# Attention scores from K and Q as they are projected: three fp16 products per head on its own rows of the array

### What is the reference?

```python
q = jnp.einsum('bnd,hde->bhne', query, Wq) + bq[None, :, None, :]
k = jnp.einsum('bmd,hde->bhme', key, Wk) + bk[None, :, None, :]
q = q / jnp.sqrt(jnp.asarray(q.shape[-1], q.dtype))
logits = jnp.einsum('bhne,bhme->bhnm', q, k)
logits = logits + -10000000000.0 * (1.0 - mask)
attn = jax.nn.softmax(logits, axis=-1)
```

### What was edited?

K and Q stay in the layout in which the projection leaves them: 128 partitions hold two heads in layer 0 (64 rows each) and four in layer 1 (32 rows each), with the high and the low part in two planes of the free dimension. A chunk of scores is three products over the head's own 64 or 32 rows: high by high, high by low, low by high. In each step the first chunk of unit u and the second chunk of unit u-1 are issued alternately, product by product; neighbouring units are different heads, so these two lie on different row groups and in different banks. A unit's scores are therefore complete one step later, and its transposes and values follow one step later. The scale and the sign of Q go into the weight and the scale of the reduction. Keys and queries are written by one ScalarE and one VectorE instruction per chunk instead of two, or instead of several per tile; the zeroing of Q and GpSimd's copies fall away.

```diff
-        k_parts = sb("k_parts", [P, 2 * T, M], F16)
+        kparts = sb("kparts", [P, 2, T, M], F16)
-        qhi, qlo = sb("qhi", [P, H, S], F16), sb("qlo", [P, H, S], F16)
-        q32 = sb("q32", [P, 2, S])
+        qparts = sb("qparts", [P, 2, T, S], F16)
...
-                    def scores(u):
+                    def score_part(u, c, x):
 
                         h, nt = head_of(u, G), tile_of(u, G)
-                        if u >= 2:
-                            pe.wait_ge(s["ttr_done"], u - 1)
-                        for c in range(2):
-                            o = ps_ring[0:ST, 2 * (u % 2) + c, 0:MC]
-                            q_hi, q_lo = (x[:, h, nt * ST:(nt + 1) * ST] for x in (qhi, qlo))
-                            k = k_parts[:, h // (G // 2), c * MC:(c + 1) * MC]
-                            nc.tensor.matmul(o, q_hi, k, start=True, stop=False)
-                            last = nc.tensor.matmul(o, q_lo, k, start=False, stop=True)
-                        last.then_inc(s["scores_ready"], 1)
+                        j, rows = h // G, slice(h % G * DH, (h % G + 1) * DH)
+                        qx, kx = ((0, 0), (0, 1), (1, 0))[x]
+                        return nc.tensor.matmul(ps_ring[0:ST, 2 * (u % 2) + c, 0:MC],
+                                                qparts[rows, qx, j, nt * ST:(nt + 1) * ST],
+                                                kparts[rows, kx, j, c * MC:(c + 1) * MC],
+                                                start=(x == 0), stop=(x == 2),
+                                                tile_position=(h % G * DH, 0), skip_group_check=True)
+
+                    def scores(step):
+
+                        if 2 <= step < U:
+                            pe.wait_ge(s["ttr_done"], step - 1)
+                        for x in range(3):
+                            if step < U:
+                                score_part(step, 0, x)
+                            if step >= 1:
+                                last = score_part(step - 1, 1, x)
+                        if step >= 1:
+                            last.then_inc(s["scores_ready"], 1)
...
-                        for step in range(U + 2 + PG):
-                            if step < U:
+                        for step in range(U + 3 + PG):
+                            if step <= U:
                                 scores(step)
-                            if 0 <= step - 2 < U:
-                                transposes(step - 2)
-                            g, k = divmod(step - 2 - PG, PG)
+                            if 0 <= step - 3 < U:
+                                transposes(step - 3)
+                            g, k = divmod(step - 3 - PG, PG)
...
+                        elif kind == "query":
+                            nc.scalar.activation(qparts[:, 0, j, :], o[:, 0:S], ACT.Identity, bias=bq[:, j:j + 1])\
+                                .then_inc(s["hi_done"], 1)
                         else:
                             e, c = j // 2, j % 2
-                            for half in range(2):
-                                own = slice(half * P // 2, (half + 1) * P // 2)
-                                last = nc.scalar.activation(k_parts[own, 2 * e + half, c * MC:(c + 1) * MC],
-                                                            o[own, 0:MC], ACT.Identity, bias=bk[own, e:e + 1])
-                            last.then_inc(s["hi_done"], 1)
+                            nc.scalar.activation(kparts[:, 0, e, c * MC:(c + 1) * MC], o[:, 0:MC], ACT.Identity,
+                                                 bias=bk[:, e:e + 1]).then_inc(s["hi_done"], 1)
...
                         if kind == "query":
...
+                            nc.vector.scalar_tensor_tensor(
+                                out=qparts[:, 1, j, :], in0=o[:, 0:S], scalar=bq[:, j:j + 1], in1=qparts[:, 0, j, :],
+                                op0=ALU.add, op1=ALU.subtract).then_inc(s["free_dve"], 1)
                             return
...
-                        copies = 0
-                        for j in range(T):
-                            pool.wait_ge(s["q_lo_done"], j + 1)
-                            for g in range(G):
-                                own, partner = L.rows(g)
-                                if copies:
-                                    pool.wait_ge(s["q_spread"], copies)
-                                nc.gpsimd.tensor_copy(qlo[partner, j * G + g, :], qlo[own, j * G + g, :])\
-                                    .then_inc(s["q_spread"], 1)
-                                copies += 1
```

More of the change, by code:

```diff
@@ L85, in job @@
         return self.jobs.index((kind, j))
-    def rows(self, g):
-        own, partner = g * self.dh, (g * self.dh + P // 2) % P
-        return slice(own, own + self.dh), slice(partner, partner + self.dh)
 def flamingo(nc, a, out):
@@ L186, in attention_layer @@
         gate_out = sb("gate_out", [P, 1])
+        QK_SCALE = WSCALE * WSCALE * DH ** 0.5
         sel = sb("sel", [H, T, P])
-        k_parts = sb("k_parts", [P, 2 * T, M], F16)
+        kparts = sb("kparts", [P, 2, T, M], F16)
         v = sb("v", [P, MT, L.width])
-        qhi, qlo = sb("qhi", [P, H, S], F16), sb("qlo", [P, H, S], F16)
-        q32 = sb("q32", [P, 2, S])
+        qparts = sb("qparts", [P, 2, T, S], F16)
         negmask = sb("negmask", [ST, NT, M])
@@ L206, in attention_layer @@
         if first:
-            stage32 = k_parts[:, :, :].rearrange("p t m -> p (t m)").bitcast(F32)
+            stage32 = kparts[:, :, :, :].rearrange("p x t m -> p (x t m)").bitcast(F32)
         else:
@@ L276, in piece_source, with piece_scale @@
             return piece_bank(c).rearrange("p (t n) -> p t n", t=KT)
+        def piece_scale(c):
+            return -WSCALE if pieces[c][0] == "Wq" else WSCALE
         def piece_bank(c):
@@ L302, in attention_layer @@
                  "x_ready",
-                 "zeroed", "sel_steps", "small", "late_loaded", "scaled", "piece_tr", "piece_hi", "piece_lo",
-                 "next_loaded", "stored", "ring_full", "hi_done", "free_act", "free_dve", "q_spread", "q_hi_done",
-                 "q_lo_done"]
+                 "sel_steps", "small", "late_loaded", "scaled", "piece_tr", "piece_hi", "piece_lo",
+                 "next_loaded", "stored", "ring_full", "hi_done", "free_act", "free_dve"]
         names += [f"piece{i}" for i in range(9)]
@@ L511, in _ @@
                     if attn:
-                        for step in range(U + 2 + PG):
-                            if step < U:
+                        for step in range(U + 3 + PG):
+                            if step <= U:
                                 scores(step)
-                            if 0 <= step - 2 < U:
-                                transposes(step - 2)
-                            g, k = divmod(step - 2 - PG, PG)
+                            if 0 <= step - 3 < U:
+                                transposes(step - 3)
+                            g, k = divmod(step - 3 - PG, PG)
                             if g >= 0:
                                 values(g, k)
-                            if step == U + 3:
+                            if step == U + 4:
                                 reciprocals()
-                            if kv and step in (U, U + 1):
-                                ring_job(step - U)
+                            if kv and step in (U + 1, U + 2):
+                                ring_job(step - U - 1)
                         for kind, j in L.tail:
@@ L564, in high_part @@
                         o = ps_ring[:, r % 4, :]
-                        if kind == "query":
-                            sem, count = freed(jobs, r)
-                            act.wait_ge(s[sem], count)
-                            for g in range(G):
[L570 to L574, removed]
                         act.wait_ge(s["ring_full"], r + 1)
@@ L641, in _ @@
                                     act.wait_ge(s["scaled"], 2)
-                                if i == L.first_jobs.index(("query", 0)):
-                                    act.wait_ge(s["zeroed"], 2)
                                 high_part(i)
@@ L651, in _ @@
                                 last = nc.scalar.activation(piece_of(wh, i, t), piece_source(i, t), ACT.Copy,
-                                                            scale=WSCALE)
+                                                            scale=piece_scale(i))
                             last.then_inc(s["piece_hi"], 1)
@@ L665, in low_part @@
                             return
+                        dve.wait_ge(s["hi_done"], sum(k != "value" for k, _ in jobs[:r + 1]))
                         if kind == "query":
[L667 to L677, removed]
+                            nc.vector.scalar_tensor_tensor(
+                                out=qparts[:, 1, j, :], in0=o[:, 0:S], scalar=bq[:, j:j + 1], in1=qparts[:, 0, j, :],
```

(23 more changed lines are left out.)

### Where does the old version spend its time?

One profiled execution on the slowest core, in us unless ns is written; L12 is line 12 of the kernel. 1 busy time (PEld: TensorE's weight loads), 2 busy tenths in 40 slices (PEclk: granted clock), 3 DMA queues, 4 the chain that ended last, 5 costly groups with the idle time before them and its releaser, 6 DMA issues. The chain is left out here.

```text
span 2695.9 us, 42438 instructions
## 1 busy us (share of the span) xinstructions
PE 2533.8 (94%) x16380; PEld 1700.7 (63%) x16380; DVE 1548.3 (57%) x3198; ACT 1407.6 (52%) x2922; POOL 334.5 (12%) x628
## 2 busy tenths in 40 slices
PE   7899999999999999999987999899998999979999
PEld 4576666766767667676665666666676666644444
DVE  6464554655546555465555766667576675655332
ACT  5554545545446454464544766667566675621000
POOL 2103002030030300302102010101101011020000
PEclk9999999999999999999998999999999999989999
DMA  6000000000000000000202110201102010020001
GB/s 167 22 24 8 15 24 21 24 8 15 24 21 24 8 15 24 16 6 24 77 1 50 48 54 0 54 1 53 35 18 54 1 53 20 27 93 32 32 0 55
DMA packets 50426, 84.02 MB, mean 31 GB/s; under 512 B 8168, under 2 KB 14312, under 8 KB 50288
## 3 DMA queue, kind: packets, MB, share of 16 engines
q1 hardware_dynamic: 44544, 80.31, 10.3%
q10 hardware_dynamic: 5744, 1.61, 0.3%
HBM read 70.90 MB, written 11.01 MB: 30 GB/s over the span
## 5 line engine op out<-in xcount | busy, mean ns | idle before, releaser
L747 DVE CUSTOM_DVE_ANT_0 L_slots<-ps_ring,L_negmask 112x750 f32<-112x750 f32 x512 | 480.1, 939 | 351.2 <-PE ps_ring L397 347.5
L612 ACT ACTIVATE L_slots<-L_slots,L_mins 112x750 f32<-112x750 f32 x512 | 471.1, 920 | 168.6 <-DVE L_mins L747 166.6
L408 PE MATMUL ps_tr<-ident,L_slots 112*125 112x112 f32 x3072 | 425.3, 275 | 1.7 <-ACT L_slots L612 1.6
L408 PEld LDWEIGHTS ps_tr<-ident,L_slots 112*125 112x125 f32 x3072 | 401.2, 190 | 35.0 <-issue 12.2
L396 PE MATMUL ps_ring<-L_k_parts,L_qhi 128*112 128x375 f16 x1024 | 357.5, 350 | 59.1 <-issue 42.4
L422 PE MATMUL ps_pv<-L_ptm,L_v 125*64 125x224 f32 (+1 forms) x3072 | 374.4, 365 | 0.1
L397 PE MATMUL ps_ring<-L_k_parts,L_qlo 128*112 128x375 f16 x1024 | 339.5, 332 | 0.0
L571 ACT ACTIVATE L_qhi<-L_q 64x224 f16<-64x224 f32 (+1 forms) x512 | 198.3, 387 | 269.3 <-DVE L_q L669 264.4
L604 ACT ACTIVATE L_ptm<-ps_tr 125x336 f32<-125x336 f32 x512 | 228.2, 446 | 193.2 <-PE ps_tr L408 191.2
L686 DVE SCALAR_TENSOR_TENSOR L_k_parts<-ps_ring,L_bk,L_k_parts 64x375 f16<-64x375 f32 x384 | 233.8, 609 | 153.3 <-ACT L_k_parts L592 147.8
L759 DVE COPY L_ptm<-ps_tr 125x336 f32<-125x336 f32 x512 | 257.2, 502 | 38.7 <-PE ps_tr L408 38.6
(11 more groups left out here) (160 smaller groups left out, 3462.2 us busy)
## 6 DMA issues: line engine op xcount, KB each, us to landing
L_k_parts<-in_ctx_dram SPq DMA_DIRECT2D x24, 448.0 KB
L_ctx_stage<-in_ctx_dram SPq DMA_DIRECT2D x24, 448.0 KB
arena<-_ffn_expert_weights_dram SPq DMA_DIRECT2D x8, 1024.0 KB, 6.7
x_after<-L_xr SPq DMA_DIRECT2D x16, 448.0 KB, 3.1
L_mask_int<-in_mask_BxSxS_if_dram SPq DMA_DIRECT2D x8, 656.2 KB, 9.3
L_xq<-in_x_dram SPq DMA_DIRECT2D x8, 448.0 KB, 5.2
L_xr<-in_x_dram SPq DMA_DIRECT2D x8, 448.0 KB, 4.6
L_xq<-x_after SPq DMA_DIRECT2D x8, 448.0 KB, 5.6
```

The costliest lines, as they stand in the source:

```text
L408: last = nc.tensor.transpose(ps_tr[0:MP, half, t * ST:(t + 1) * ST], slot(u)[:, m * MP:(m + 1) * MP], ident[0:ST, 0:ST])
L612: nc.scalar.activation(slot(u), slot(u), ACT.Exp, bias=mins[:, u:u + 1], scale=-1.0, accum_out=sums[:, tile_of(u, G), head_of(u, G):head_o ...
L747: nc.vector.tensor_tensor_reduce(out=slot(u).rearrange("p (c n) -> p c n", c=2), in0=ps_ring[0:ST, 2 * (u % 2):2 * (u % 2) + 2, 0:MC], in1 ...
```

### What were the times without the change?

| | before |
|---|---|
| time, median of 3 | 2697.41 us (2696.87 to 2703.93) |
| span of the profiled execution | 2695.9 us |
| TensorE matmul busy | 2533.8 us, 94% |
| TensorE weight load busy | 1700.7 us, 63% |
| VectorE busy | 1548.3 us, 57% |
| ScalarE busy | 1407.6 us, 52% |
| GpSimd busy | 334.5 us, 12% |
| granted TensorE clock | 0.8 of full speed in two of 40 slices of the span, 0.9 or more in the others |

### What was predicted before the run?

TensorE was taken to bound the attention loops, 512 units in all. Score gain 61 us, less 10 for layer 1's wait, plus 18 from projections, less 11 for the extra step: 58 us less, about 2640 us, range 2580 to 2715.

### Faster or slower?

Run time went up by 15.7%.

The changed kernel takes 3123.22 us (median of 4, 3118.88 to 3127.86) against 2699.98 us (2696.87 to 2703.93): 1.157 times as long, 95% interval 1.154 to 1.160. The profiled execution spans 3125.7 us against 2695.9, its mean granted TensorE clock is 0.828 of full speed against 0.971.

A forecast was written before the change was run, and what follows sets the result against it.

The forecast's parts named there:

- Four in 0.68 us is 0.17 each: Attention loops: time per score product of 375 columns, read from layer 0 before and used for the six new products.
- row groups that do not overlap: Rival, attention scores: six products in turn take 1.02 us, 174 us more, less 7; about 2865 us; slower had chance 0.20.
- products on two row groups run together: Attention scores: assumed from column groups, where six value products take 0.97 us with two groups, 0.58 with four.
- The gain of 0.12 us a unit: Attention scores, both layers: 0.56 us against 0.68, times 512 units, about 61 us less.
- one more change of the array's mode: Attention loops: changing the array's mode once more per unit costs 0.05 us, within the scores' 0.56 us.
- 61 us less: Attention loops of both layers: 0.12 us saved on scores, times 512 units.
- The wait for the reduction in layer 1: Layer 1's attention: next scores wait for the score reduction; 0.04 us a unit taken off the gain, 10 us.
- The projections: Outside the loop: of 22.9 us TensorE idle time before the value projections, 18 us counted as saved.
- The start of a batch: Each batch: one more pipeline step with unpaired products, about 0.7 us times 16, 11 us more.

### Why was the prediction wrong?

The forecast was 2640 us, 58 us less; the kernel takes 3123 us, 423 us more.

The main cause: in layer 1's attention TensorE runs at 1.2 GHz in place of 2.4. The clock falls at the start of each batch, where TensorE comes out of idle time (about 5 us in six of layer 1's eight batches, 1.5 us in two) and then waits 2.1 us in the first steps, against 0.6 us at most before. In the kernel before, the clock fell in two of layer 1's batches only, and was back 5 us after their first product; with the changed kernel's products over 32 rows it does not come back there, and all of layer 1's attention, the unchanged transposes and values with it, is done at half clock: 3.55 us a unit in place of 1.93, 101 us a batch in place of 54.5, 375 of the 430 us by which the profiled span grew. It was shown from both sides. With the products in layer 1 read over 64 rows in place of 32, nothing else changed but that each product sums two heads, the kernel took 2820.0 us and the clock rose 9 to 28 us into each batch. With 64 rows for a batch's first 16 units only it took 2822.0 us: 32-row products keep the clock, in the steady steps, once it is up. And with the products untouched but extra work of 128 rows put into the first steps, five of eight batches got their clock back and the time fell to 2966.0 us; the same extra work over 32 rows gave 3185.5 us and no rise.

The step of the prediction that failed: "Four in 0.68 us is 0.17 each" was taken over to the new products as if the clock came with the columns. It was read from rows at 2.4 GHz, and the sum has no term for the clock: it gives layer 1 a unit a little shorter than the 1.93 us of before. At the 1.2 GHz granted there, six products take 1.12 us and a unit 3.55. The case of slower time that the prediction named, row groups that do not overlap, at 2865 us, is not what happened.

Point by point:

- That products on two row groups run together was right: six in 0.62 us at the full clock, not 1.02. The Trainium skill, TensorEngine Tiling (Array Packing), "Key Properties", says that tiles of the array work independently; the trace agrees with its 0.62 us.
- The gain of 0.12 us a unit was mis-sized and turned into a loss. The prediction took the scores at 0.56 us: three pairs of products at 0.17, and 0.05, which no row of before shows, for one more change of the array's mode. The scores got 0.06 us shorter in place of 0.12, and the transposes behind them 0.10 us longer, 0.84 against 0.74. Per unit that is 0.04 us more at full clock (2.36 against 2.32 in layer 0; 1.96 against 1.93 in layer 1 over 64 rows), about 18 us over 512 units in place of 61 us less. The added time stands where the scores pass to the transposes: from the last pair to the first transpose it is 0.25 us in place of 0.16, and from the first transpose to the second 0.20 in place of 0.10, together 0.19 where 0.05 was counted. The same section of the Trainium skill says that changing the tiling mode drains TensorE. The one step that alternates products over 32 rows and over 64 others, in the run with 64 rows for 16 units, agrees: six took 1.75 us there, 0.29 each, none beside another. That the 0.19 us between scores and transposes has the same cause is argued, not shown.
- The wait for the reduction in layer 1, counted as 10 us, is not there where the values run: with layer 1 over 64 rows, at full clock, no idle time stands ahead of the scores. It is there before the values come in, 0.2 us a step at full clock and 1.04 us twice at the start of every batch.
- The projections were counted as 18 us less. The value projections have no idle time left where they had 22.9 us, and up to layer 1's first batch the stretches outside the attention got 30 us shorter in all; 18 of these stand before the first attention, which starts at 97.7 us in place of 115.6. But the stretches behind layer 1's batches got 24 us longer; the last transposes and values run at 1.2 GHz there too, and with layer 1's products over 64 rows these stretches took 27 us less. So all that is outside the attention is only 5.6 us shorter.
- The start of a batch was counted as one step more, 11 us. TensorE's idle time before score products grew by 43 us, from 59.1 to 102.5, some 31 of it by the waits in the first steps. Layer 0's attention takes 61 us more, of which its 0.04 us a unit make some 10; much of the rest is the clock, which is at 1.2 GHz for about 3 to 24 us of a batch in place of 0 to 7. With layer 0 over 32 of its 64 rows the kernel took 3306.9 us: there the clock stayed low for about 20 us in one batch and for the whole 125 us in another.

The Trainium skill, TensorE: Matmul & The Clock Gate, "Part 1: The HAM clock gate", says that the throttled state is the default and that activity releases it, to one of two levels. The stretches agree in the two levels, 0.50 and 1.00, and in that 0.50 lasts until some work lifts it; but TensorE was busy for 96.92 of 99.00 us by the profile and nothing was released. What stays open is why the same extra work lifted the clock in five batches and not in three. In the five the clock had fallen at the first product or up to 0.5 us before it, in the three 1.3 us before it or 0.9 and 2.1 us after it; no run varied this. Open is also whether it is the rows of one product or of those that run together that tell, since every pair of score products over 32 rows filled 64 rows of the array, and whether it is the rows or the array's mode, which goes with them. Open too is why the clock came back late in seven of eight batches of layer 0 with 32-row products, and in none of layer 1; the two loops also differ in their value products. A start without the fall was not tried either, nor was the idle time ahead of a batch tried apart from the waits in its first steps.

### What carries over to other kernels?

Six score products took 0.62 us over 64 rows and over 32: a product over fewer rows saves no time at the same clock, and it may leave TensorE at half of it, which also doubles work that nobody touched. Before cutting the rows of a stage's main products, look at how the stage begins: if TensorE idles before it or waits in its first steps, the products that follow are what must bring the clock back. After such a change, look at the granted clock by stretch before anything else; an unchanged group whose mean duration grew (here the transposes, 275 to 370 ns) says the same.

### What did the runs show of the hardware?

- The clock has a memory: the same loop of 32-row products ran at 1.00 to the batch's end where the clock was up when it came (64 rows for the first 16 units: 2822.0 us), and at 0.50 for the whole 101 us where it was not, with TensorE busy for 96.92 of 99.00 us by the profile.
- Products on different row groups run together without being issued alternately: issued three and three, they took 0.63 us against 0.62.
- Products over 32 rows and over 64 other rows, in turn, did not run together: six took 1.75 us, 0.29 each, where six of one size took 0.62.
- In layer 0, with 32 of its 64 rows read, the rise came after about 25 us in one batch, after 103 us in another, and in one not within the attention's 125 us.
